# A graph network on one Trainium2 core: three picked tiles instead of two in every step of the first phase

## The chip, the cores and the metric

The kernel runs on one core of a Trainium2 chip. The core has five engines with a queue of instructions each: TensorE (PE in the rows, PEld for its weight loads), VectorE (DVE), ScalarE (ACT), GpSimd (POOL) and SyncE (SP, which here only issues DMAs). They meet through semaphores. The metric is the device time of one execution in microseconds (us), lower is better; the time before is the median of three runs.

## The reference

There are 12500 nodes with 32 channels and 400000 edges, sorted by destination. The first phase of the kernel is the first of four message-passing layers, cut here to what matters:

```python
src, dst = edge_index
x1 = silu(edge_radial @ W1 + b1)        # per edge: 8 -> 64
x2 = silu(x1 @ W2 + b2)                 # 64 -> 64
tpw = x2 @ W3 + b3                      # 64 -> 4 * 8 * 8, four 8x8 matrices per edge
hs_e, hv_e = h[src, :8], h[src, 8:].reshape(-1, 8, 3)
m0 = ALPHA * (einsum('eu,euw->ew', hs_e * sh0, W00) + c * einsum('eui,ei,euw->ew', hv_e, sh1, W110))
m1 = ALPHA * (einsum('eu,ei,euw->ewi', hs_e, sh1, W01) + einsum('eui,euw->ewi', hv_e * sh0, W10))
agg = segment_sum(concat([m0, m1]), dst, n_atoms) / 4
```

Three convolution layers with the same edges follow, then the output; the change does not touch them. What matters below is `h[src]`: the 32 channels of the source node of each edge.

## The kernel before

The edges are cut into 3125 tiles of 128, and 32 tiles make a step; the first phase has 98 steps (0 to 97). In a step, each tile needs its 128 source rows in SBUF (`xg`, two buffers, by the step's parity). There are two ways to get them.

A **gathered** tile costs one indirect DMA that POOL issues (`gather_sources`, line 677), 32 of them in a step without picks. POOL fills quarter `q` (8 tiles) of a buffer once the features of that quarter two steps before are made (`feat_ready`).

A **picked** tile comes from a matrix product on data in SBUF. ACT forms a one-hot matrix of the 128 edges over 7 blocks of 128 windows of 16 nodes (`far`, line 844, 7 instructions; `near`, line 850). PE multiplies it with the node table, split into a high and a low part, into PSUM bank `FIRST_PICK` (`first_pick` and `pick_product`, line 1867, 14 matmuls). DVE selects the one node of the 16 per edge by a multiplication with a column mask and a sum (`first_select`, lines 1321 and 1325). Work for the picks of step i+1 is done in step i. Before the change, tiles 23 and 31 of every step from 5 on are picked, so that POOL issues 30 gathers a step.

The rest of a step runs over eight groups `e` = 0 to 7 of four tiles. For each, in this order:

- PE: a layer of the small network for later groups (`second_layer`, line 1839, at even `e`; `first_layer`, line 1833, at odd `e`), the sums over items of group `e` (`item_sums`, line 1892), the third layer for group `e` + 2 (lines 1852 and 1857). At `e` = 0 also `l0_turn` (line 1815), at `e` = 6 `l0_degrees` (line 1822). After `e` = 7 comes `first_layer` for the next step.
- DVE: at even `e` the features of the next 8 tiles (lines 1353 to 1362), then the products of group `e` (lines 1397 and 1401). After the products of an even `e` > 0, `sum_inputs` (line 1305) reads the one PSUM bank in which PE sums pairs of groups; the last pair's `sum_inputs` stands behind the first features of the next step. The one-hot of the slots (line 1384) and the column mask (`first_columns`, line 1312) stand at `e` = 0, the scan of the step before behind `e` = 3, and in steps 2 to 15 one pass of `count_runs` (line 1332) at the end.

`item_sums` of an even `e` > 0 waits for `sum_inputs` of the pair before (`pair_out`), since there is one bank. The picks' places are written out by hand: the products stand on PE behind groups 1 and 5, the selects on DVE behind groups 4 and 7. ACT has the two activations of each layer (lines 824 and 832) and forms one tile's matrix at the start of a step and one near its end.

SP issues a step's loads in one order, each behind its waits (`l0_loads`): the source indices of step i+1 (once the gathers of step i-1 have landed), the edge data `meta` of step i, the radial inputs `rad` in two halves of four DMAs, the carry flags, and the row numbers of the picks (`row_of`).

Of the kernel before, what the change touches and what calls it, by code (L numbers as in the profile page):

```python
# [49 lines left out]
PICKS = (7, 14, 15, 22, 23, 30, 31)  # L50
FIRST_PICKS = slice(4, 7, 2)
FIRST_AHEAD = 1
FIRST_PRODUCTS = {1: 0, 5: 1}
FIRST_SELECTS = {4: 0, 7: 1}
FOUR = ((0, 0), (0, 1), (1, 0), (1, 1))
# [24 lines left out]
def graph_kernel(nc, nodes, edges, a, out):  # L80
# [32 lines left out]
    with ctx:  # L113
# [32 lines left out]
        assert FORM_FROM % 2 == 0  # L146
        first_tiles = PICKS[FIRST_PICKS]
        FP = len(first_tiles)
        FORMED = FP * (NARROW.steps - 1 - FORM_FROM)
        assert NARROW.steps <= P  # L150
# [218 lines left out]
        def rows_in(path, par, q, phase, twice, late=False):  # L369

            if phase < 0:
                return 0
            whole = 2 * steps_of(path, par)
            if phase == 0 and path.picks:
                left = QUART - sum(QUART * q <= s < QUART * q + QUART for s in first_tiles)
                unpicked = FORM_FROM + 2 * (1 - par)
                if isinstance(twice, int):
                    got = 8 * QUART * min(twice, unpicked) + 8 * left * max(twice - unpicked, 0)
                    padding = (sum(s >= last_tiles(path) and s not in first_tiles
                                   for s in range(QUART * q, QUART * q + QUART))  # L380
                               if twice == whole and (path.steps - 1) % 2 == par else 0)
# [44 lines left out]
        def sync_program(sp, path):  # L426
# [139 lines left out]
            def load_first_picks(s, par):  # L566

                if not isinstance(s, int) or s > FORM_FROM + 2:
                    sp.wait_ge(first_row_hot, FP * (s - FORM_FROM - 2))
                sp.sem_inc(loads_go, 1)  # L570
                sp.dma_start(row_of[:, par, 0:FP, :], pick_rows[ds(s, 1), :]
                             .rearrange("o (k e) -> o k e", e=P)[:, FIRST_PICKS, :].to_broadcast([P, FP, P])
                             ).then_inc(first_row_loaded[par], 16)
# [99 lines left out]
        def pool_program(pool, path):  # L673
# [56 lines left out]
            def first_gathers(i, par, twice):  # L730
# [66 lines left out]
        def scalar_program(act, path):  # L797
# [54 lines left out]
            def l0_step(i, groups, par=0, twice=0, rest=False, ahead=False):  # L852

                two, one = row_hot[:, 0, 0:FIRST_AHEAD], row_hot[:, 1, 0:FP - FIRST_AHEAD]
                coming = row_of[:, 1 - par, FIRST_AHEAD:FP, :]
                after = row_of[:, par, 0:FIRST_AHEAD, :]
                n = i - FORM_FROM
                for f in range(4):
                    if f + 2 < groups:
                        second_layer(i, f + 2)  # L860
                    if ahead and f == 3:
                        act.wait_ge(first_row_loaded[par], 8 * (twice - FORM_FROM))
                        if not isinstance(n, int) or n >= 0:
                            act.wait_ge(first_pick_done, FP * n + FIRST_AHEAD)
                        far(two, after).then_inc(first_form, 1)
                        act.wait_ge(first_form, 2 * n + 3)
                        near(two, FIRST_AHEAD)
                    if f + 3 < groups:
                        first_layer(i, f + 3)
                    if rest and f == 0:  # L870
                        if due(n):
                            act.wait_ge(first_pick_done, FP * n)
                        far(one, coming).then_inc(first_form, 1)
                        act.wait_ge(first_form, 2 * n + 2)
                        near(one, FP - FIRST_AHEAD)

# [204 lines left out]
        def vector_program(dve, path, steps_before):  # L1081
# [226 lines left out]
            first_picked, _ = part(TABLES_AT + NI, (CH, J))  # L1308

            def first_columns(i, par):  # L1310

                v.tensor_tensor(col_hot[:, FP * par:FP * par + FP, :], slot_ids[:].unsqueeze(1).to_broadcast([P, FP, J]),
                                pick_col[:, ds(i + 1, 1), FIRST_PICKS].rearrange("p o k -> p (o k)").unsqueeze(2)
                                .to_broadcast([P, FP, J]), ALU.is_equal).then_inc(first_col_hot, 1)

            def first_select(i, par, k):

                n = FP * (i - FORM_FROM) + k
                dve.wait_ge(first_pick_done, n + 1)
                dve.wait_ge(first_col_hot, i - FORM_FROM + 1)  # L1320
                v.tensor_tensor(first_picked, ps[:, FIRST_PICK, :].rearrange("p (j c) -> p c j", c=CH),
                                col_hot[:, FP * par + k, :].unsqueeze(1).to_broadcast([P, CH, J]), ALU.mult
                                ).then_inc(first_pick_out, 1)
                dve.wait_ge(first_pick_out, 2 * n + 1)
                v.tensor_reduce(xg[:, 1 - par, first_tiles[k], :], first_picked, AX.X, ALU.add
                                ).then_inc(first_pick_out, 1)
                dve.wait_ge(first_pick_out, 2 * n + 2)

# [7 lines left out]

            def l0_step(i, par, twice, prior, with_scan, with_count=False, late=False, picks=False):

# [28 lines left out]
                for q4 in range(4):  # L1367
# [22 lines left out]
                    for e in (2 * q4, 2 * q4 + 1):  # L1390
# [58 lines left out]
            for i in range(2, FORM_FROM + 2):  # L1449
                l0_step(i, i % 2, 2 * (i // 2 + 1), i * per0 + (base0 - SCAN), True, True, late=picks,  # L1450
                        picks=picks and i >= FORM_FROM)
            with dve.Fori((FORM_FROM + 2) // 2, COUNTED // 2) as j:
                l0_step(2 * j, 0, 2 * j + 2, 2 * per0 * j + (base0 - SCAN), True, True, late=picks, picks=picks)
                l0_step(2 * j + 1, 1, 2 * j + 2, 2 * per0 * j + (base0 - SCAN + per0), True, True, late=picks,
                        picks=picks)
            v.nop().then_inc(runs_ready, 1)
            with dve.Fori(COUNTED, whole_pairs(FORM_FROM + 2, STEPS - 1), 2) as i:
                l0_step(i, 0, i + 2, i * per0 + (base0 - SCAN), True, late=picks, picks=picks)
                l0_step(i + 1, 1, i + 2, i * per0 + (base0 - SCAN + per0), True, late=picks, picks=picks)
            for i in range(whole_pairs(FORM_FROM + 2, STEPS - 1), STEPS):  # L1460
                l0_step(i, i % 2, 2 * (i // 2 + 1), i * per0 + (base0 - SCAN), True, late=picks,
                        picks=picks and i + 1 < STEPS)
            steps[0] = base0 - SCAN + STEPS * per0
# [310 lines left out]
        def tensor_program(pe, path):  # L1774
# [95 lines left out]

            def first_pick(i, k):

                n = FP * (i - FORM_FROM) + k
                if isinstance(n, int) and n == 0:
                    pe.wait_ge(pick_ready, 2)
                pe.wait_ge(first_row_hot, n + 1)
                if due(n):
                    pe.wait_ge(first_pick_out, 2 * n - 1)
                hot = row_hot[:, k // FIRST_AHEAD, k % FIRST_AHEAD]
                pick_product(FIRST_PICK, hot, 0).then_inc(first_pick_done, 1)  # L1880

            def l0_step(i, groups, picks=False):

# [14 lines left out]
                for e in range(8):  # L1898
# [15 lines left out]
                    if picks and e in FIRST_PRODUCTS:  # L1914
                        first_pick(i, FIRST_PRODUCTS[e])

# [12 lines left out]
            with pe.Fori(1, FORM_FROM) as i:  # L1929
                l0_step(i, 7)  # L1930
            l0_step(FORM_FROM, 7, bool(path.picks))
# [239 lines left out]
```

## Time and profile before

| | |
|---|---|
| median of 3 runs | 13352.61 us (13350.07 to 13355.64) |
| the profiled execution's own time | 13400.16 us |
| its span, first to last instruction | 13398.3 us |
| mean granted TensorE clock | 0.982 of full |
| busy share: PE, DVE, ACT, POOL | 95%, 80%, 61%, 74% |
| column mask (line 1312), once in each of steps 4 to 96 | 219.6 to 3720.1 us |

Shares of busy time are averages over all four phases, and the ends of matmuls are modelled. The first phase is read by itself: rows of a stretch, of an engine in order of time, and of who waited for whom. `x8` in a row of the timeline says that eight instructions of a line were merged; a bracket gives the idle time before the instruction and what ended it.

### The profile page before, as it was taken

How to read it: one execution, taken by the hardware profiler on the slowest of the kernel's cores; microseconds unless marked ns; L12 is line 12 of the kernel's file. 1: busy time of each engine (PE TensorE's matmuls, PEld its weight loads, DVE VectorE, ACT ScalarE, POOL GpSimd, SP SyncE). 2: the span in 40 equal slices, each digit the busy share in tenths (PEclk: the TensorE clock that was granted, in tenths of full speed). 3: DMA queues.
4: the chain of work that ended last, by engine and by line, in shares of the span. 5: the costliest groups of instructions: out<-in, count | busy, mean ns of one | idle time of the engine just before them, and what ended most of it. 6: DMA issues, size and time to landing. Idle time of an engine off the chain costs nothing.

```text
span 13398.3 us, 251103 instructions
## 1 busy us (share of the span) xinstructions
PE 12753.2 (95%) x78935; PEld 9470.1 (71%) x78935; DVE 10652.3 (80%) x17071; ACT 8114.0 (61%) x15213; POOL 9966.2 (74%) x10358
## 2 busy tenths in 40 slices
PE   7999999999989999999989999999998999999997
PEld 3444444444468888888878888888886888888886
DVE  7988888888877777777777777777777777777777
ACT  2333333333357777777767777777775777777775
POOL 7777777777767777777767777777776777777775
PEclk9999999999999999999999999999999999999998
DMA  2111111111111111111111111111111111111111
GB/s 56 26 26 25 26 26 26 26 25 26 26 43 33 34 35 33 35 33 34 35 43 33 35 34 33 35 33 34 34 33 42 35 33 34 35 33 35 33 34 44
DMA packets 964304, 444.46 MB, mean 33 GB/s; under 512 B 683471, under 2 KB 916908, under 8 KB 963952
## 3 DMA queue, kind: packets, MB, share of 16 engines
q0 software_dynamic: 333568, 183.72, 9.0%
q1 hardware_dynamic: 459608, 230.01, 6.6%
q10 hardware_dynamic: 171032, 29.61, 1.2%
q8 instruction: 42, 0.69, 0.0%
q14 instruction: 54, 0.44, 0.0%
HBM read 405.66 MB, written 36.84 MB: 33 GB/s over the span
## 4 chain that ended last, share of the span: by engine, by line
POOL 70%; issue 24%; DVE 3%; PE 1%; DMA 1%; POOLq 0%; SPq 0%; ACT 0%; DVEq 0%; ACTq 0%
POOL xg L677 69%; DVE big L1401 1%; PE ps L1892 0%; DMA xg<-in_x,idx 0%; POOL big L677 0%; PE ps L1833 0%; DMA big<-in_rad 0%; POOLq L707 0%; PE ps L1857 0%; PE ps L1978 0%; DMA meta_items<-big 0%; SPq L520 0%; DVE big L1397 0%; DMA agg_rows<-rts 0%; POOLq L778 0%
## 5 line engine op out<-in xcount | busy, mean ns | idle before, releaser
L677 POOL DMA_INDIRECT xg<-x_rows,idx x7329 | 7031.4, 959 | 2309.5 <-issue 2233.7
L1867 PE MATMUL ps<-x_high,row_hot 128*128 128x512 f32 (+1 forms) x15636 | 5848.6, 376 | 103.2 <-DVE big L1610 90.9
L1867 PE MATMUL ps<-x_low,row_hot 128*128 128x512 f32 (+1 forms) x15636 | 5556.3, 374 | 0.0
L963 ACT ACTIVATE row_hot<-row_of,window_ids 128x256 fp32r<-128x256 f32 (+1 forms) x8232 | 3195.3, 469 | 1319.2 <-PE ps L1867 1319.2
L1867 PEld LDWEIGHTS ps<-x_high,row_hot 128*128 128x128 f32 x15636 | 2943.8, 188 | 979.8 <-issue 329.6
L677 POOL DMA_INDIRECT xg<-in_x,idx x2941 | 2844.8, 967 | 914.2 <-issue 909.3
L1867 PEld LDWEIGHTS ps<-x_low,row_hot 128*128 128x128 f32 x15636 | 2947.0, 188 | 545.4
L1610 DVE TENSOR_TENSOR big<-ps,col_hot 128x512 f32<-128x512 f32 x2058 | 1413.7, 687 | 1694.8 <-DMA xg<-x_rows,idx 1444.0
L1978 PE MATMUL ps<-big 128*128 128x128 f32 x18816 | 2396.8, 281 | 8.2 <-DVE big L1622 8.2
L1978 PEld LDWEIGHTS ps<-big 128*128 128x128 f32 x18816 | 2202.3, 192 | 11.9 <-DVE big L1622 9.1
L968 ACT ACTIVATE row_hot<-row_hot 128x1792 fp32r<-128x1792 f32 (+1 forms) x1176 | 1777.6, 1512 | 90.6 <-ACT row_hot L963 0.4
L1028 ACT COPY big<-ps 128x1024 f32<-128x1024 f32 x1176 | 1187.7, 1010 | 755.2 <-PE ps L1978 722.0
L1614 DVE TENSOR_REDUCE xg<-big 128x32 f32<-128x512 f32 x2058 | 1412.7, 686 | 70.2
L1622 DVE TENSOR_TENSOR big<-ps,xg 128x1024 f32<-128x1024 f32 x1176 | 1437.9, 1223 | 30.9
L1602 DVE TENSOR_TENSOR big<-big,ps 128x1024 f32<-128x1024 f32 x1176 | 1423.3, 1210 | 0.0
L1401 DVE TENSOR_TENSOR big<-ps,big 128x768 f32<-128x768 f32 x1568 | 1420.0, 947 | 0.0
L824 ACT ACTIVATE big<-ps,b 128x512 f32<-128x512 f32 x392 | 269.8, 688 | 1345.0 <-PE ps L1833 1345.0
L832 ACT ACTIVATE big<-ps,b 128x512 f32<-128x512 f32 x392 | 269.2, 687 | 1110.6 <-PE ps L1839 1110.6
L1892 PE MATMUL ps<-big,onehot 128*32 128x512 f32 x6272 | 881.6, 626 | 60.5 <-DVE big L1401 52.5
L1857 PE MATMUL ps<-w,big 64*128 64x256 f32 x6272 | 824.8, 383 | 0.0
L1857 PEld LDWEIGHTS ps<-w,big 64*128 64x128 f32 x6272 | 610.4, 191 | 82.5
L1833 PE MATMUL ps<-big,w 128*128 128x512 f32 x784 | 466.6, 678 | 204.0 <-DMA big<-in_rad 201.9
(169 smaller groups left out, 9070.0 us busy)
## 6 DMA issues: line engine op xcount, KB each, us to landing
row_of<-pick_rows SPq DMA_DIRECT2D x294, 448.0 KB
xg<-x_rows,idx POOLq DMA_INDIRECT x7329, 2.4
xg<-in_x,idx POOLq DMA_INDIRECT x2941, 2.4
carry<-carry_items SPq DMA_DIRECT2D x392, 48.0 KB
agg_rows<-rts ACTq DMA_DIRECT2D x294, 64.0 KB
meta<-in_coord_t SPq DMA_DIRECT2D x294, 48.0 KB
big<-in_rad SPq DMA_DIRECT2D x784, 16.0 KB
row_of<-pick_rows SPq DMA_DIRECT2D x93, 128.0 KB
```

The lines of the kernel that those rows point to most:

```text
L677: return nc.gpsimd.indirect_dma_start(out=dst_tile, out_offset=None, in_=table, in_offset=bass.IndirectOffsetOnAxis(ap=index, axis=0))
L963: far = nc.scalar.activation(hot[:, :, b, :], row_of[:, par, ks.start:ks.stop, :], ACT.Abs, bias=window_ids[:, b:b + 1], scale=-1.0)
L968: nc.scalar.activation(hot, hot.bitcast(F32), ACT.Relu, bias=1.0, scale=-1.0).then_inc(row_hot_ready, len(ks))
L1028: nc.scalar.copy(layer.S[:, par, :, n * ch:n * ch + n, :].rearrange("p k n s -> p n k s"), ps[:, two, :].rearrange("p b (n k s) -> p (b n) ...
L1401: made = v.tensor_tensor(pr[:, h, :, 1:4], tpw[:, h, 1].unsqueeze(2).to_broadcast(every), four[:, h, :, 1:4].unsqueeze(3).to_broadcast(eve ...
L1602: v.tensor_tensor(layer.bm[:, ch % 4], hat_outer[:, its].rearrange("p n c b -> p n (c b)").unsqueeze(3) .to_broadcast([P, tiles, 16, count ...
L1610: v.tensor_tensor(picked, ps[:, 5 + (PK * par + k) % 2, :].rearrange("p (j c) -> p c j", c=CH), col_hot[:, k, :].unsqueeze(1).to_broadcast ...
L1614: v.tensor_reduce(xg[:, par, path.picks[k], :], picked, AX.X, ALU.add).then_inc(pick_out, 1)
L1622: v.tensor_tensor(layer.xm[:, ch % 4], hat_low[:, its].unsqueeze(3).to_broadcast([P, tiles, GROUP, CH]), xg[:, par, its, :].unsqueeze(2).t ...
L1857: tr = nc.tensor.matmul(both[:, h, :, j, :], h2_s[rows[h], f % 2, at:at + P], w3[rows[h], :].rearrange("p (t x) -> p t x", t=2), start=Fal ...
L1867: tr = nc.tensor.matmul(ps[:, bank, 0:wide], hot[:, b, :], x_part[:, b * ROW:b * ROW + wide], start=(b == begin and n == 0), stop=(b == WB ...
L1978: tr = nc.tensor.matmul(ps[:, 2 * (ch % 2) + r // (tiles // 2), at:at + wide], layer.xm[:, ch % 4, r].rearrange("p a c -> p (a c)"), layer ...
```

## The change

Tile 15 is picked beside tiles 23 and 31, so that POOL issues 29 gathers a step. The products move on PE behind groups 2, 4 and 6, the first two selects on DVE behind groups 4 and 6, and the third select behind group 0 of the next step. ACT forms two tiles' matrices near the end of a step and one at its start. In SP's loads, the radial inputs are issued ahead of `meta`. The semaphores count in units of 6 per step instead of one per pick, and PE's loop holds two steps instead of one.

```diff
-FIRST_PICKS = slice(4, 7, 2)
-FIRST_AHEAD = 1
-FIRST_PRODUCTS = {1: 0, 5: 1}
-FIRST_SELECTS = {4: 0, 7: 1}
+FIRST_PICKS = (slice(2, 7, 2), slice(2, 7, 2))
+UNITS = 6
+FIRST_PRODUCTS = {2: {1: 0, 5: 1}, 3: {2: 0, 4: 1, 6: 2}}
+FIRST_SELECTS = {2: {4: 0, 7: 1}, 3: {4: 0, 6: 1}}
+FIRST_LATE = {2: {}, 3: {0: 2}}
...
-                load_meta(i, par, 0 if early and i < 2 else i - 1, sh_table, 5, META, in_frame)
                 load_radials(i, 0)
                 load_radials(i, 1)
+                load_meta(i, par, 0 if early and i < 2 else i - 1, sh_table, 5, META, in_frame)
...
-                gather_sources(a["x"], 0, par, twice, free, padded if last else STEP, first_tiles if late else ())
+                gather_sources(a["x"], 0, par, twice, free, padded if last else STEP, first_tiles[par] if late else ())
...
-                two, one = row_hot[:, 0, 0:FIRST_AHEAD], row_hot[:, 1, 0:FP - FIRST_AHEAD]
+                now, then = 1 - par, par
+                two, one = row_hot[:, 0, 0:AHEAD_OF[then]], row_hot[:, 1, 0:FP[now] - AHEAD_OF[now]]
...
             def first_select(i, par, k):
-                n = FP * (i - FORM_FROM) + k
-                dve.wait_ge(first_pick_done, n + 1)
+                unit, n = UNIT[1 - par], i - FORM_FROM
+                dve.wait_ge(first_pick_done, UNITS * n + unit * (k + 1))
...
-                        if picks and e in FIRST_SELECTS:
-                            first_select(i, par, FIRST_SELECTS[e])
+                        if picked and e in FIRST_LATE[FP[par]]:
+                            first_select(i - 1, 1 - par, FIRST_LATE[FP[par]][e])
+                        if picks and e in FIRST_SELECTS[FP[1 - par]]:
+                            first_select(i, par, FIRST_SELECTS[FP[1 - par]][e])
...
-                if due(n):
-                    pe.wait_ge(first_pick_out, 2 * n - 1)
+                if due(n) or k:
+                    pe.wait_ge(first_pick_out, 2 * UNITS * n + 2 * unit * k - (unit if k else UNIT[par]))
...
-            with pe.Fori(FORM_FROM + 1, STEPS - 1) as i:
-                l0_step(i, 7, bool(path.picks))
+            with pe.Fori(FORM_FROM + 2, whole_pairs(FORM_FROM, STEPS - 1), 2) as i:
+                l0_step(i, 7, 0, picks)
+                l0_step(i + 1, 7, 1, picks)
```

The engines' orders show what these tables of numbers do. The first place is PE from the item sums of group 1 to those of group 2 (line 1892 before, 1902 in the change). Before:

```order
L1892 MATMUL ps<-big,onehot 32x512 [waits prod_ready1]
...
L1852 MATMUL ps<-row_hot,ones_r 128x512 [waits prod_ready1]
...
L1857 MATMUL ps<-w,big 128x2x128 x4
...
L1867 MATMUL ps<-x_high,row_hot 128x512 [waits first_pick_out]
...
L1867 MATMUL ps<-x_low,row_hot 128x64
L1839 MATMUL ps<-big,w 128x512 [waits h1_act1]
L1892 MATMUL ps<-big,onehot 32x512 [waits pair_out0,prod_ready2]
```

And in the change:

```order
L1902 MATMUL ps<-big,onehot 32x512 [waits prod_ready1]
...
L1861 MATMUL ps<-row_hot,ones_r 128x512 [waits prod_ready1]
...
L1866 MATMUL ps<-w,big 128x2x128 x4
L1848 MATMUL ps<-big,w 128x512 [waits h1_act1]
L1902 MATMUL ps<-big,onehot 32x512 [waits pair_out0,prod_ready2]
...
L1866 MATMUL ps<-w,big 128x2x128 x4
...
L1876 MATMUL ps<-x_high,row_hot 128x512 [waits first_pick_out]
```

The product of a pick (its first and last matmul are shown before) stood ahead of group 2's sums and now stands behind them and behind the third layer of group 4. A line of dots stands for rows that are left out.

The second place is DVE from the column mask to the first `sum_inputs` of the step (line 1305 before, 1309 in the change). Before:

```order
L1312 TENSOR_TENSOR col_hot<-slot_ids,pick_col 128x32
L1397 TENSOR_TENSOR big<-ps,big 128x64x8 [waits tpw_ready0]
L1397 TENSOR_TENSOR big<-ps,big 128x64x8 [waits tpw_ready1]
L1401 TENSOR_TENSOR big<-ps,big 128x32x24 x2
L1353 TENSOR_TENSOR big<-xg,meta 128x8x8 [waits x_in_even1]
L1397 TENSOR_TENSOR big<-ps,big 128x64x8 [waits tpw_ready2,feat_ready1]
L1305 TENSOR_REDUCE big<-ps 128x32 [waits part_ready,pair_done0]
```

And in the change:

```order
L1319 TENSOR_TENSOR col_hot<-slot_ids,pick_col 128x48
L1404 TENSOR_TENSOR big<-ps,big 128x64x8 [waits tpw_ready0]
L1328 TENSOR_TENSOR big<-ps,col_hot 128x512 [waits first_col_hot]
L1332 TENSOR_REDUCE xg<-big 128x32 [waits first_pick_out]
L1404 TENSOR_TENSOR big<-ps,big 128x64x8 [waits tpw_ready1,first_pick_out]
L1408 TENSOR_TENSOR big<-ps,big 128x32x24 x2
L1404 TENSOR_TENSOR big<-ps,big 128x64x8 [waits tpw_ready2,feat_ready1]
L1309 TENSOR_REDUCE big<-ps 128x32 [waits part_ready,pair_done0]
```

The two instructions of a select now stand between the products of groups 0 and 1, ahead of `sum_inputs`.

The third place is SP's loads of one step in the loop, before:

```order
L493 DMA idx<-in_src_t 128x32
L500 ISA [waits meta_used]
L500 DMA meta<-meta_items 128x32
L502 DMA meta<-in_sh_t 128x128
L520 ISA [waits h1_ready1]
L520 DMA big<-in_rad 8x4x128
L511 DMA carry<-carry_items 128x3x32
L571 DMA row_of<-pick_rows 128x2x128
```

And in the change:

```order
L496 DMA idx<-in_src_t 128x32
L523 ISA [waits h1_ready1]
L523 DMA big<-in_rad 8x4x128
L503 ISA [waits meta_used]
L503 DMA meta<-meta_items 128x32
L505 DMA meta<-in_sh_t 128x128
L514 DMA carry<-carry_items 128x3x32
L574 DMA row_of<-pick_rows 128x3x128
```

The eight radial DMAs (one is shown) stand ahead of `meta`, and the last load has three tiles instead of two.

## Rows read from the trace of the kernel before

**Rows 1.** The page's part 4: the chain that ended last, share by engine.
```profile
POOL 70%; issue 24%; DVE 3%; PE 1%; DMA 1%; POOLq 0%; SPq 0%; ACT 0%; DVEq 0%; ACTq 0%
```

**Rows 2.** Groups of instructions, POOL, 1000 to 3000 us: count, busy, mean ns, idle.
```profile
L677 POOL DMA_INDIRECT xg<-in_x,idx x1577 | 1519.7, 964 | 481.0 <-issue 477.6 <-DVE big L1362 3.4
```

**Rows 3.** Line 1312, once a step: durations, first and last start, us.
```profile
L1312 DVE TENSOR_TENSOR col_hot<-slot_ids,pick_col x93: 176/184/189, 219.6 to 3720.1; 128x32 f32<-128x32 f32 x93
```

**Rows 4.** Who waited for whom, 1000 to 3000 us: total, times, longest.
```profile
DVE big L1305 <- PE ps L1892: 210.1, 98, 5.2
...
PE ps L1833 <- DMA big<-in_rad: 105.0, 46, 3.6
```

**Rows 5.** Busy time by engine in stretches; two whole steps are the last rows.
```profile
core 0: us, PE busy (x) PEld busy (x) DVE busy (x) ACT busy (x) POOL busy (x), PEclk, DMA share, GB/s
...
1000.00:2000.00 1000.00, 927.79 (x5213) 445.24 (x5212) 857.17 (x1552) 320.09 (x679) 759.54 (x789) 0.97 0.15 26
...
2009.90:2051.26 41.36, 37.22 (x198) 17.56 (x199) 32.72 (x60) 12.23 (x26) 31.30 (x34) 0.92 0.17 25
2051.26:2086.29 35.03, 34.25 (x199) 16.67 (x199) 32.46 (x60) 12.23 (x26) 26.80 (x28) 1.00 0.15 27
```

**Rows 6.** PE busy and granted clock behind the wait in the longer step.
```profile
2026.90:2031.00 4.10, 3.81 (x10) 0.50 0.36 45
```

**Rows 7.** PE in order of time: the longer step's wait, then the shorter step.
```profile
2027.19 2.07 PE L1833 MATMUL ps<-big,w 128*128 128x512 f32 x2 [3.36 <-DMA big<-in_rad]
...
2051.26 1.12 PE L1839 MATMUL ps<-big,w 128*128 128x512 f32 x2 [0.78 <-ACT big L824]
...
2058.80 0.50 PE L1867 MATMUL ps<-x_high,row_hot 128*128 128x512 f32 x1
...
2061.79 1.10 PE L1839 MATMUL ps<-big,w 128*128 128x512 f32 x2
2062.83 1.06 PE L1892 MATMUL ps<-big,onehot 128*32 128x512 f32 x8
...
2078.15 1.10 PE L1839 MATMUL ps<-big,w 128*128 128x512 f32 x2
...
2082.09 1.06 PE L1892 MATMUL ps<-big,onehot 128*32 128x512 f32 x8
...
2084.38 1.12 PE L1833 MATMUL ps<-big,w 128*128 128x512 f32 x2
2086.29 1.13 PE L1839 MATMUL ps<-big,w 128*128 128x512 f32 x2 [0.78 <-ACT big L824]
```

**Rows 8.** DVE in order of time, the select in two steps and the shorter step.
```profile
2045.37 0.27 DVE L1353 TENSOR_TENSOR big<-xg,meta 128x64 f32<-128x64 f32 x1 [0.63 <-DVE xg L1325]
...
2058.09 0.68 DVE L1305 TENSOR_REDUCE big<-ps 128x32 f32<-128x512 f32 x1
...
2068.19 0.68 DVE L1321 TENSOR_TENSOR big<-ps,col_hot 128x512 f32<-128x512 f32 x1
...
2069.62 0.69 DVE L1397 TENSOR_TENSOR big<-ps,big 128x512 f32<-128x512 f32 x1
...
2083.30 0.69 DVE L1305 TENSOR_REDUCE big<-ps 128x32 f32<-128x512 f32 x1 [1.63 <-PE ps L1892]
```

**Rows 9.** SP's queue in order of time: loads of the longer step.
```profile
2022.84 0.35 SPq L500 DMA_DIRECT2D meta<-meta_items  x1
...
2024.08 3.67 SPq L520 DMA_DIRECT2D big<-in_rad  x8
```

**Rows 10.** ACT, 4000 to 5000 us: forming two tiles' matrices in a later phase.
```profile
4004.03 2.89 ACT L963 ACTIVATE row_hot<-row_of,window_ids 128x256 fp32r<-128x256 f32 x7
```

**Rows 11.** ACT, groups by shape, 4000 to 5000 us: the instruction behind those seven.
```profile
L968 ACT ACTIVATE row_hot<-row_hot 128x1792 fp32r<-128x1792 f32 x95 | 161.2, 1697 | 8.7
```

**Rows 12.** DVE in order of time: the counting pass of steps 6 and 7.
```profile
332.16 3.48 DVE L1332 TENSOR_SCALAR_CACHE_REDUCE big<-root,half_ids 128x3136 f32<-128x3136 f32 x1 [0.19 <-DVE xg L1325]
...
369.05 3.48 DVE L1332 TENSOR_SCALAR_CACHE_REDUCE big<-root,half_ids 128x3136 f32<-128x3136 f32 x1 [0.18 <-DVE xg L1325]
```

More of the change, by code:

```diff
@@ L146, in graph_kernel @@
         assert FORM_FROM % 2 == 0
-        first_tiles = PICKS[FIRST_PICKS]
-        FP = len(first_tiles)
-        FORMED = FP * (NARROW.steps - 1 - FORM_FROM)
+        first_tiles = [PICKS[own] for own in FIRST_PICKS]
+        FP = [len(tiles) for tiles in first_tiles]
+        AHEAD_OF = [n - 1 for n in FP]
+        UNIT = [UNITS // n for n in FP]
+        FORMED = UNITS * (NARROW.steps - 1 - FORM_FROM)
         assert NARROW.steps <= P
@@ L374, in rows_in @@
             if phase == 0 and path.picks:
-                left = QUART - sum(QUART * q <= s < QUART * q + QUART for s in first_tiles)
+                left = QUART - sum(QUART * q <= s < QUART * q + QUART for s in first_tiles[par])
                 unpicked = FORM_FROM + 2 * (1 - par)
@@ L378, in rows_in @@
                     got = 8 * QUART * min(twice, unpicked) + 8 * left * max(twice - unpicked, 0)
-                    padding = (sum(s >= last_tiles(path) and s not in first_tiles
+                    padding = (sum(s >= last_tiles(path) and s not in first_tiles[par]
                                    for s in range(QUART * q, QUART * q + QUART))
@@ L568, in load_first_picks @@
                 if not isinstance(s, int) or s > FORM_FROM + 2:
-                    sp.wait_ge(first_row_hot, FP * (s - FORM_FROM - 2))
+                    sp.wait_ge(first_row_hot, UNITS * (s - FORM_FROM - 2))
                 sp.sem_inc(loads_go, 1)
-                sp.dma_start(row_of[:, par, 0:FP, :], pick_rows[ds(s, 1), :]
-                             .rearrange("o (k e) -> o k e", e=P)[:, FIRST_PICKS, :].to_broadcast([P, FP, P])
+                sp.dma_start(row_of[:, par, 0:FP[par], :], pick_rows[ds(s, 1), :]
+                             .rearrange("o (k e) -> o k e", e=P)[:, FIRST_PICKS[par], :].to_broadcast([P, FP[par], P])
                              ).then_inc(first_row_loaded[par], 16)
@@ L852, in l0_step @@
             def l0_step(i, groups, par=0, twice=0, rest=False, ahead=False):
-                two, one = row_hot[:, 0, 0:FIRST_AHEAD], row_hot[:, 1, 0:FP - FIRST_AHEAD]
-                coming = row_of[:, 1 - par, FIRST_AHEAD:FP, :]
-                after = row_of[:, par, 0:FIRST_AHEAD, :]
+                now, then = 1 - par, par
+                two, one = row_hot[:, 0, 0:AHEAD_OF[then]], row_hot[:, 1, 0:FP[now] - AHEAD_OF[now]]
+                coming = row_of[:, now, AHEAD_OF[now]:FP[now], :]
+                after = row_of[:, then, 0:AHEAD_OF[then], :]
                 n = i - FORM_FROM
@@ L863, in l0_step @@
                         if not isinstance(n, int) or n >= 0:
-                            act.wait_ge(first_pick_done, FP * n + FIRST_AHEAD)
+                            act.wait_ge(first_pick_done, UNITS * n + UNIT[now] * AHEAD_OF[now])
                         far(two, after).then_inc(first_form, 1)
                         act.wait_ge(first_form, 2 * n + 3)
-                        near(two, FIRST_AHEAD)
+                        near(two, UNIT[then] * AHEAD_OF[then])
                     if f + 3 < groups:
@@ L871, in l0_step @@
                         if due(n):
-                            act.wait_ge(first_pick_done, FP * n)
+                            act.wait_ge(first_pick_done, UNITS * n)
                         far(one, coming).then_inc(first_form, 1)
                         act.wait_ge(first_form, 2 * n + 2)
-                        near(one, FP - FIRST_AHEAD)
+                        near(one, UNIT[now] * (FP[now] - AHEAD_OF[now]))
             def l0_rows(i):
@@ L1335, in count_runs, with l0_step @@
                     dve.wait_ge(runs_counted, i - 1)
-            def l0_step(i, par, twice, prior, with_scan, with_count=False, late=False, picks=False):
+            def l0_step(i, par, twice, prior, with_scan, with_count=False, late=False, picks=False, picked=False):
                 dve.wait_ge(meta_loaded[par], 2 * loads(path, par, 0, twice))
@@ L1450, in vector_program @@
                 l0_step(i, i % 2, 2 * (i // 2 + 1), i * per0 + (base0 - SCAN), True, True, late=picks,
-                        picks=picks and i >= FORM_FROM)
+                        picks=picks and i >= FORM_FROM, picked=picks and i > FORM_FROM)
             with dve.Fori((FORM_FROM + 2) // 2, COUNTED // 2) as j:
-                l0_step(2 * j, 0, 2 * j + 2, 2 * per0 * j + (base0 - SCAN), True, True, late=picks, picks=picks)
+                l0_step(2 * j, 0, 2 * j + 2, 2 * per0 * j + (base0 - SCAN), True, True, late=picks, picks=picks, picked=picks)
                 l0_step(2 * j + 1, 1, 2 * j + 2, 2 * per0 * j + (base0 - SCAN + per0), True, True, late=picks,
-                        picks=picks)
+                        picks=picks, picked=picks)
             v.nop().then_inc(runs_ready, 1)
             with dve.Fori(COUNTED, whole_pairs(FORM_FROM + 2, STEPS - 1), 2) as i:
-                l0_step(i, 0, i + 2, i * per0 + (base0 - SCAN), True, late=picks, picks=picks)
-                l0_step(i + 1, 1, i + 2, i * per0 + (base0 - SCAN + per0), True, late=picks, picks=picks)
+                l0_step(i, 0, i + 2, i * per0 + (base0 - SCAN), True, late=picks, picks=picks, picked=picks)
+                l0_step(i + 1, 1, i + 2, i * per0 + (base0 - SCAN + per0), True, late=picks, picks=picks, picked=picks)
             for i in range(whole_pairs(FORM_FROM + 2, STEPS - 1), STEPS):
                 l0_step(i, i % 2, 2 * (i // 2 + 1), i * per0 + (base0 - SCAN), True, late=picks,
-                        picks=picks and i + 1 < STEPS)
+                        picks=picks and i + 1 < STEPS, picked=picks)
             steps[0] = base0 - SCAN + STEPS * per0
@@ L1869, in pick_product, with first_pick, l0_step @@
                 return tr
-            def first_pick(i, k):
-                n = FP * (i - FORM_FROM) + k
-                if isinstance(n, int) and n == 0:
+            def first_pick(i, par, k):
+                unit, n = UNIT[1 - par], i - FORM_FROM
+                if isinstance(n, int) and n == 0 and k == 0:
                     pe.wait_ge(pick_ready, 2)
-                pe.wait_ge(first_row_hot, n + 1)
-                if due(n):
-                    pe.wait_ge(first_pick_out, 2 * n - 1)
-                hot = row_hot[:, k // FIRST_AHEAD, k % FIRST_AHEAD]
-                pick_product(FIRST_PICK, hot, 0).then_inc(first_pick_done, 1)
-            def l0_step(i, groups, picks=False):
+                pe.wait_ge(first_row_hot, UNITS * n + unit * (k + 1))
+                if due(n) or k:
+                    pe.wait_ge(first_pick_out, 2 * UNITS * n + 2 * unit * k - (unit if k else UNIT[par]))
+                ahead = AHEAD_OF[1 - par]
+                hot = row_hot[:, k // ahead, k % ahead]
+                pick_product(FIRST_PICK, hot, 0).then_inc(first_pick_done, unit)
+            def l0_step(i, groups, par=0, picks=False):
                 def item_sums(e):
@@ L1913, in l0_step @@
                         l0_degrees(i)
-                    if picks and e in FIRST_PRODUCTS:
-                        first_pick(i, FIRST_PRODUCTS[e])
+                    products = FIRST_PRODUCTS[FP[1 - par]]
+                    if picks and e in products:
+                        first_pick(i, par, products[e])
                 if groups == 7:
@@ L1930, in tensor_program @@
                 l0_step(i, 7)
-            l0_step(FORM_FROM, 7, bool(path.picks))
-            with pe.Fori(FORM_FROM + 1, STEPS - 1) as i:
-                l0_step(i, 7, bool(path.picks))
+            picks = bool(path.picks)
+            for i in range(FORM_FROM, FORM_FROM + 2):
+                l0_step(i, 7, i % 2, picks)
+            with pe.Fori(FORM_FROM + 2, whole_pairs(FORM_FROM, STEPS - 1), 2) as i:
+                l0_step(i, 7, 0, picks)
+                l0_step(i + 1, 7, 1, picks)
+            for i in range(whole_pairs(FORM_FROM, STEPS - 1), STEPS - 1):
+                l0_step(i, 7, i % 2, picks)
             l0_step(STEPS - 1, 4)
```

22 lines of the change are left out of this document (12 added, 10 removed).

## The prediction

> **What bounds the kernel now.** I read the chain of waits first. POOL and its issue time hold 94% of it [rows 1], so look at POOL's gathers in the first phase: 1577 in 2000 us, 0.96 us busy each, and all other time put down to issue, with 3.4 us of waiting for DVE [rows 2]. POOL works without a pause. A gather costs 2000 / 1577 = 1.27 us, 30 of them 38.05 us, and that is the step: the column mask runs 93 times from 219.6 to 3720.1 us, 92 periods of 38.05 us [rows 3].
>
> Next, how much room do the others have? The table of waits shows PE waiting 105 us for radial inputs and DVE 210 us for PE [rows 4], in some 52.6 steps (1577 / 30). The stretch shows PE 93% and DVE 86% busy [rows 5]. An average hides what matters, so I took two neighbouring steps, from one line 1839 at a step's start to the next. The longer lasts 41.36 us: PE waits 3.36 us for radials [rows 7], and its clock is then granted at 0.50 (the lower level, 1.2 GHz) for some 4 us [rows 6]. The shorter has no such wait and lasts 35.03 us at clock 1.00, PE busy for 34.25 us of it and idle for 0.78 us behind ACT at its start [rows 5, 7]. So PE's own step is 35.03 us; POOL holds it to 38.05 on average, through SP: the radials are issued behind the index load, which waits for gathers. PE's room is 38.05 - 35.03 = 3.02 us a step, DVE's larger: in the shorter step it waits 1.63 us for PE [rows 8], so it needs 33.40.
>
> **The change part by part.** *One gather fewer*: 29 x 1.27 = 36.8 us of POOL a step. This is a gain only if PE and DVE can follow.
>
> *One product more on PE*, 93 steps. A product runs from line 1867 at 2058.80 to the next line at 2061.79, 2.99 us [rows 7]. Nothing covers it but the wait for radials: 35.03 + 2.99 = **38.02 us**. PE is now the slower engine, by 1.2 us over POOL, and at the pace POOL had before. The room of 3.02 us is used up.
>
> *One select more on DVE*: 2068.19 to 2069.62, 1.43 us [rows 8]; 33.40 + 1.43 = 34.83 us of work, below PE's 38.02, hence nothing by the sum. But its place counts. Item sums of group 2 wait for the first sum_inputs. In the shorter step that ends at 2058.09 + 0.68 = 2058.77 [rows 8], and the item sums start at 2062.83 [rows 7]: 4.06 us of slack. Both sides hang on the same event, the last item sums of the step before, for which DVE waited 1.63 us. The change takes the product (2.99) out from ahead of group 2 and puts the late select (1.43) on DVE's side: 4.06 - 2.99 - 1.43 = -0.36. PE now waits there, 0.36 us plus the passing of a semaphore. From PE to DVE that takes 0.15 us: item sums end at 2082.09 + 1.06, line 1305 starts at 2083.30 [rows 7, 8]. From DVE to PE no row shows it; between 0 and 0.15 I take 0.09, so **0.45 us** together, with bounds of 0 (DVE may start earlier than it did) and 1.08 (0.45 plus the 0.63 us by which the instruction behind a select started late at 2045.37 [rows 8]). Behind PE's wait stand group 2's sums, the third layer of group 4 and the product, and DVE waits for the latter two later, with time to spare: 38.02 + 0.45 = **38.47 us**.
>
> Here the Trainium skill speaks against the step that decides. Its page "Perfetto Trace Analysis", section "Identifying the Most-Contended Engine", says that matmul busy time misjudges TensorE since matmuls are pipelined, and that weight-load busy time shows the headroom. In the shorter step weight loads are busy for 16.67 of 35.03 us [rows 5], so by it a product of 2.99 us would fit and the sum would be POOL's. The trace does not agree: PE's step has one gap of 0.78 us, and the 14 matmuls of a product hold up the next line by 2.99 us. I go by that.
>
> *Radials first on SP.* Eight radial DMAs go ahead of two meta DMAs, so they start 1.24 us earlier (2024.08 - 2022.84 [rows 9]). While POOL held PE this would not change the pace, only PE's lag behind POOL, once by 1.2 us; with PE slower than POOL the index loads run ahead and the wait for radials (2.0 us a step, rows 4) ends anyway, and with it the half clock. That is already in the 35.03. Queued behind the radials' wait for PE (h1_ready) are now meta, carry and row_of, later by some 3.7 us of issue [rows 9], and the next index load. Meta is used at the next step's first features, most of a step later: nothing. If that cover were gone, DVE would lose those 3.7 us. The row_of load of three tiles instead of two has no row here; it lies between 0 and the whole issue of 3.67 us for eight radials, and is used most of a step later: nothing.
>
> *ACT* forms two tiles near the step's end: 2.89 + 1.70 = 4.6 us [rows 10, 11], between the activation behind line 1839 (2078.15) and that behind line 1833 (2084.38). The third product now lies between the two, so 6.2 + 3.0 = 9.2 us are there for 4.6 + 0.7 of work: nothing; if the product moved away again, 0.9 us would still be left. The wider column mask adds half of 0.18 us at most [rows 3]; the longer loop body on PE has its branch in the 0.78 us idle, and I give both nothing.
>
> *Steps 4 to 15* also have the counting pass on DVE. Two of its starts lie 36.89 us apart without a wait for PE [rows 12]; with the third select 38.32. That is 0.15 under 38.47, and DVE cannot use all of a step. Between 0 and 0.85 us more I take 0.45, 12 times: +5 us.
>
> **Sum:** 93 x (38.47 - 38.05) = +39, +5, -1: **+43 us**. The sum is made against the profiled execution (13400.16 us), which is 47.5 us, 0.36%, above the median. I add it to the median: 13352.6 + 43 = 13396 us. If the profiler lengthens the gathers but not the matmuls, up to 13 us (0.36% of 3500 us) come on top.
>
> **The rivals.** *B, not slower: PE binds, without the new wait.* It decides if DVE reaches the first sum_inputs 0.45 us earlier than its rows say. Then 93 x (38.02 - 38.05) = -3, and with what the counting steps add, 0: **13353 us**. For it: 0.36 us is the difference of larger numbers. Against: both sides start from the same event and no row varies by more than some tenths.
>
> *C, faster: POOL stays the bound.* PE hides the product as if its gaps were wider than they look, and gathers set the step: 92 x 1.27 = -117 us, **13236 us**. It is what the rule of the Trainium skill's page "Perfetto Trace Analysis" would give. For it: PE waited in the table of waits. Against: the shorter step's single gap; PE would have to lose 1.2 us of work a step.
>
> *D, slower still: the late gap.* The 0.63 us gap behind a select [rows 8] recurs in the late select, on the path. 93 x 1.05 + 5 = +103: **13456 us**. For: it stands in about half the steps before. Against: in the shorter step the instruction behind the select came at once.
>
> *E: the clock.* The new wait brings the half clock each step. The longer step cost 41.36 - 35.03 - 3.36 = 2.97 us beyond its wait, 93 times: +319, **13672 us**. Against: 0.78 us of idling left the clock at 1.00 [rows 5].
>
> **How the numbers follow.** Forecast 0.52, B 0.22, C 0.05, D 0.18, E 0.03. The predicted time is the forecast's. About 0.2% (27 us) is what a measurement can tell. Faster is C: 0.05. Same is B and the low end of the forecast (a wait under 0.3 us), 0.05: 0.27. Slower is the rest: 0.68. The range goes from B, less 13 us for its unknowns, to D with the profiler's 13 us: 13340 to 13470; C, E and the far ends of the others, under 0.2, are left out.
>
> **What would show it.** In the profile after: POOL idle between gathers, waiting for features; no wait of PE for radials, clock 1.00 in the first phase; a step of 38.5 us between two column masks; PE waiting some 0.4 us for line 1309 at group 2; ACT's forming off the path. The forecast is wrong if the step is under 37.5 us, if PE still waits for radials, or if POOL remains without a pause.

## The result, and the profile after

The changed kernel takes 13424.28 us (median of 5 runs, 13418.75 to 13426.34) where the kernel before takes 13352.61 us (5 runs): +71.7 us, ratio 1.0052, 95% interval 1.0040 to 1.0065. It is slower, as forecast, inside the stated range, and by more than the 43 us of the sum. The time alone does not tell the forecast from rival D: it lies 28 us above the one (13396 us) and 32 us below the other (13456 us). The rows that follow decide between them.

The chain of waits of the changed kernel, share by engine:

```profile
POOL 53%; issue 20%; PE 18%; DVE 9%; DMA 0%; POOLq 0%; DVEq 0%; ACT 0%; SPq 0%; ACTq 0%
```

POOL and its issue held 94% of the chain before [rows 1] and hold 73% now. PE and DVE together rose from 4% to 27% of the span, and the first phase, up to the next phase's first gather at 3901.0 us, is 29% of it: in that phase the chain has changed hands. POOL's gathers, 1000 to 3000 us, show the same from its side:

```profile
L680 POOL DMA_INDIRECT xg<-in_x,idx x1508 | 1435.6, 952 | 564.6 <-issue 446.8 <-DVE big L1369 117.8
```

POOL issued 1508 gathers in 2000 us instead of 1577 and waited 117.8 us for DVE's features (line 1369), against 3.4 us before [rows 2]. Who waited for whom in the same stretch, changed kernel (total us, times, longest):

```profile
DVE big L1309 <- PE ps L1902: 183.8, 104, 3.3
...
PE ps L1848 <- ACT big L827: 40.4, 52, 0.8
...
PE ps L1902 <- DVE big L1309: 28.7, 52, 0.6
```

PE waits for nothing but ACT at a step's start, 0.78 us, and, once in each of 52 steps, `sum_inputs` (line 1309): 28.7 / 52 = 0.55 us. The 105 us of waiting for radial inputs [rows 4] are gone. Busy time by engine (PE, PEld, DVE, ACT, POOL, then the granted clock, DMA share, GB/s) in a stretch, changed kernel:

```profile
1000.00:2000.00 1000.00, 965.49 (x5505) 502.52 (x5502) 881.92 (x1586) 353.69 (x676) 718.76 (x756) 1.00 0.15 27
```

The clock is 1.00 instead of 0.97 [rows 5], PE is busy for 97% of the time, and the step is longer all the same. One step of the changed kernel on PE, in order of time, from line 1848 at its start to the next:

```profile
2004.82 1.13 PE L1848 MATMUL ps<-big,w 128*128 128x512 f32 x2 [0.78 <-ACT big L827]
...
2014.05 1.07 PE L1902 MATMUL ps<-big,onehot 128*32 128x512 f32 x8 [0.56 <-DVE big L1309]
...
2016.33 0.50 PE L1876 MATMUL ps<-x_high,row_hot 128*128 128x512 f32 x1
...
2019.32 1.10 PE L1842 MATMUL ps<-big,w 128*128 128x512 f32 x2
...
2043.34 1.12 PE L1848 MATMUL ps<-big,w 128*128 128x512 f32 x2 [0.78 <-ACT big L827]
```

The step is 2043.34 - 2004.82 = 38.52 us. A product takes 2019.32 - 2016.33 = 2.99 us, as it did [rows 7], and the 0.56 us stand at group 2. On DVE in that step the place is to be seen:

```profile
2001.83 0.69 DVE L1309 TENSOR_REDUCE big<-ps 128x32 f32<-128x512 f32 x1 [3.33 <-PE ps L1902]
...
2005.59 0.68 DVE L1328 TENSOR_TENSOR big<-ps,col_hot 128x512 f32<-128x512 f32 x1
...
2007.09 0.69 DVE L1404 TENSOR_TENSOR big<-ps,big 128x512 f32<-128x512 f32 x1
...
2013.22 0.68 DVE L1309 TENSOR_REDUCE big<-ps 128x32 f32<-128x512 f32 x1
```

The late select takes 1.50 us (2005.59 to 2007.09), and behind it `sum_inputs` ends at 2013.90; PE's group 2 starts at 2014.05. DVE itself has 3.33 us to spare in the step: it is late in one place only, and PE stands at that place.

ACT's forming of two tiles beside its activations, and SP's loads, changed kernel:

```profile
2034.06 2.90 ACT L847 ACTIVATE row_hot<-row_of,window_ids 128x256 fp32r<-128x256 f32 x7
2037.05 1.70 ACT L853 ACTIVATE row_hot<-row_hot 128x1792 fp32r<-128x1792 f32 x1
2042.60 0.69 ACT L827 ACTIVATE big<-ps,b 128x512 f32<-128x512 f32 x1 [3.85 <-PE ps L1842]
```

```profile
2010.38 1.66 SPq L523 DMA_DIRECT2D big<-in_rad  x4
...
2015.54 0.34 SPq L496 DMA_DIRECT2D idx<-in_src_t  x1
2030.33 1.71 SPq L523 DMA_DIRECT2D big<-in_rad  x4
```

ACT is done 3.85 us before its next activation can start. An index load goes out 15 us ahead of the first radial half that follows it in SP's order, and a half now waits for PE to free its buffer: in 1000 to 3000 us SP waits for PE 104 times, twice a step, 1600.9 us in all.

### The profile page after: what moved, and what is told of

It reads as the page before. It is cut to its first block, busy times and chain, and to the rows that moved or that the text cites. A ratio compares the mean times of both kernels' runs of the same rounds, so it can differ in the third digit from the quotient of the medians.

```text
span 13421.7 us, 254927 instructions
## 1 busy us (share of the span) xinstructions
PE 12941.6 (96%) x80237; PEld 9697.9 (72%) x80237; DVE 10774.9 (80%) x17257; ACT 8241.2 (61%) x15213; POOL 9815.3 (73%) x10265
## 4 chain that ended last, share of the span: by engine, by line
POOL 53%; issue 20%; PE 18%; DVE 9%; DMA 0%; POOLq 0%; DVEq 0%; ACT 0%; SPq 0%; ACTq 0%
POOL xg L680 52%; PE ps L1876 6%; PE ps L1902 4%; DVE big L1408 3%; PE ps L1866 3%; PE ps L1861 1%; PE ps L1848 1%; PE ps L1842 1%; DVE xg L1332 1%; DVE big L1309 1%; DVE big L1404 1%; DVE big L1328 0%; PE ps L1831 0%; DVE onehot L1391 0%; DVE big L1339 0%
## 5 line engine op out<-in xcount | busy, mean ns | idle before, releaser
L1876 PE MATMUL ps<-x_high,row_hot 128*128 128x512 f32 (+1 forms) x16287 | 6082.2, 375 | 72.5 <-DVE big L1619 58.0
L1876 PE MATMUL ps<-x_low,row_hot 128*128 128x512 f32 (+1 forms) x16287 | 5785.1, 374 | 0.0
L1876 PEld LDWEIGHTS ps<-x_high,row_hot 128*128 128x128 f32 x16287 | 3066.1, 188 | 969.0 <-issue 329.9
L680 POOL DMA_INDIRECT xg<-in_x,idx x2848 | 2727.6, 958 | 1032.2 <-issue 849.2
L1876 PEld LDWEIGHTS ps<-x_low,row_hot 128*128 128x128 f32 x16287 | 3069.4, 188 | 568.8
L827 ACT ACTIVATE big<-ps,b 128x512 f32<-128x512 f32 x392 | 269.6, 688 | 1835.5 <-PE ps L1842 1835.5
L2021 PE MATMUL ps<-big,w_taps 128*32 128x256 f32 x9408 | 630.8, 386 | 3.4 <-ACT big L1032 3.3
L1861 PEld LDWEIGHTS ps<-row_hot,ones_r 64*128 64x128 f32 x1568 | 146.5, 184 | 661.6 <-issue 661.6
```

Of the source, the lines that this page charges most:

```text
L680: return nc.gpsimd.indirect_dma_start(out=dst_tile, out_offset=None, in_=table, in_offset=bass.IndirectOffsetOnAxis(ap=index, axis=0))
L1876: tr = nc.tensor.matmul(ps[:, bank, 0:wide], hot[:, b, :], x_part[:, b * ROW:b * ROW + wide], start=(b == begin and n == 0), stop=(b == WB ...
```

## The experiments

Nine more kernels were run, the change and the kernel before once more among them. Eight are in two groups of four, each group on one chip together with the kernel before, whose median was 13340.0 us (24 runs) in the first and 13382.3 us (9 runs) in the second; the ninth is the kernel before with a profile, at the end of this section. Ratios compare across groups, microseconds do not. Edits are shown against the changed kernel, that of the doubled product against the kernel before. The last column of the table is worked out from the first and last column mask in each trace, divided by 92. The profiled execution need not be like the others: that of the high part took 13221.2 us, its other three 13253.1 to 13263.4; that of the change with meta first took 13412.6 us, its other four 13442.2 to 13444.9.

| kernel | ratio to before, 95% interval | step, us |
|---|---|---|
| the change, first measurement | 1.0052 (1.0040 to 1.0065) | 38.64 |
| the change, second group | 1.0044 (1.0030 to 1.0058) | 38.67 |
| third select behind group 2 | 1.0028 (1.0017 to 1.0038) | 38.26 |
| two picks, new load order and loop | 0.9998 (0.9989 to 1.0007) | 37.86 |
| three and two picks by turns | 0.9955 (0.9941 to 0.9968) | 37.27 |
| before, one product issued twice | 1.0023 (1.0014 to 1.0032) | 38.18 |
| the change, high part only | 0.9906 (0.9891 to 0.9921) | 36.61 |
| the change, meta first | 1.0046 (1.0032 to 1.0059) | 38.65 |
| three and two picks, meta first | 0.9951 (0.9937 to 0.9964) | 37.29 |

**One product more in the kernel before.** This prices the product by itself, with gathers, selects and loads untouched.

```diff
                 hot = row_hot[:, k // FIRST_AHEAD, k % FIRST_AHEAD]
+                if k == 0:
+                    pick_product(FIRST_PICK, hot, 0)
                 pick_product(FIRST_PICK, hot, 0).then_inc(first_pick_done, 1)
```

> The kernel before with the first product of a pick issued twice into the same bank (the second overwrites the first), 30 gathers, nothing else changed. Theory (PE's step without waits is 35.03 us, a product 2.99 us, together 38.02, just POOL's pace): 13352 to 13365 us, and in the trace PE hardly waits for radials any more. Rival 1 (PE's waits are no room, since they end in a chain): up to 93 x 2.99 = 278 us more, 13630 us. Rival 2 (PE has much room behind its busy time): 13352 us with waits for radials as before.

Measured: 13371.0 us against 13340.0, ratio 1.0023. All that PE waited for in 1000 to 3000 us of this kernel:

```profile
PE ps L1839 <- ACT big L824: 41.2, 53, 0.8
```

The waits for radial inputs are gone, and the 0.78 us behind ACT are all that is left. POOL does not pause in this stretch either (1581 gathers, no wait for DVE), so the two engines are nearly level in it. That PE sets the step is read from its evenness: seven periods between column masks up to 2292 us are 37.96 to 37.99 us each (38.02 was worked out), where two neighbouring steps of the kernel before lasted 41.36 and 35.03 us [rows 5]. Busy time in the same stretch, columns as above:

```profile
1000.00:3000.00 2000.00, 1958.77 (x11164) 1007.42 (x11162) 1709.78 (x3107) 643.74 (x1368) 1518.54 (x1581) 1.00 0.13 26
```

PE is busy for 98% of it at full clock. The product costs 31 us and not 278, so PE's waits were room, and the product filled it. The 31 us lie above the 0 to 13 that were expected. POOL's pace on this chip was 37.86 us (the two-picks kernel), not 38.05, and the steps with the counting pass are longer: the eleven periods that follow the first one have a mean of 39.57 us, against 37.61 in the two-picks kernel, which makes 22 of the 31 us. What lengthens them was not taken apart.

**The high part alone.** Here PE is relieved instead.

```diff
-            def pick_product(bank, hot, begin):
+            def pick_product(bank, hot, begin, parts=2):
...
-                    for n, x_part in enumerate((x_high, x_low)):
+                    for n, x_part in enumerate((x_high, x_low)[:parts]):
...
-                pick_product(FIRST_PICK, hot, 0).then_inc(first_pick_done, unit)
+                pick_product(FIRST_PICK, hot, 0, 1).then_inc(first_pick_done, unit)
```

> The changed kernel with every product of the first phase made from the high part of the node table alone (7 matmuls instead of 14; the low part is left out there, the later layers keep both). Theory (PE is what took the gain): PE's step without waits is 35.03 - 2 x 2.99 + 3 x 1.5 = 33.5 us, POOL's 29 gathers set the step again, 92 x 1.25 = 115 us less than before; waits of PE for radial inputs come back and POOL has no pause. Rival (DVE's third select or SP's order holds the step up): less than half of that gain, 13290 us or more where before is 13340.

Measured: ratio 0.9906, by medians 129 us less than before (13253.5 against 13382.3), where 115 were worked out; the runs spread over 42 us, so the 14 us between say nothing. POOL and PE in 1000 to 3000 us:

```profile
POOL xg L680 <- issue: 483.4, 1586, 0.3
...
PE ps L1842 <- DMA big<-in_rad: 69.7, 43, 2.6
PE ps L1902 <- DVE big L1309: 43.6, 77, 1.0
```

POOL has no pause, the step is 36.61 us on average, and PE waits for radials again. The whole gain of a gather less arrives as soon as PE has time, with the third select, the late place, ACT's two tiles and the order of loads all in. Waits at line 1309 are there too, 77 of 0.57 us on average, and do not keep the gain away, since POOL sets the step here.

**The third select behind group 2.**

```diff
-FIRST_LATE = {2: {}, 3: {0: 2}}
+FIRST_LATE = {2: {}, 3: {2: 2}}
```

> The changed kernel with the third select behind group 2 of the next step (after sum_inputs) instead of behind group 0. Theory (PE sets the step, and the late select ahead of sum_inputs adds the wait of 0.55 us that the trace shows at group 2): the wait goes, the step falls from 38.52 to 37.97 us, 93 x 0.55 = 51 us less than the change, about 13373 us. Rival (DVE's work sets the step, or the wait only moves to another place): 13424 us as the change, within 10 us.

Measured: 13377.5 us against 13340.0, ratio 1.0028; the change has 1.0044 to 1.0052, so 0.16 to 0.24%, 21 to 32 us, came back, not 51. PE in one step of this kernel, all of its waits:

```profile
2064.32 1.13 PE L1848 MATMUL ps<-big,w 128*128 128x512 f32 x2 [0.78 <-ACT big L827]
...
2082.82 1.06 PE L1902 MATMUL ps<-big,onehot 128*32 128x512 f32 x8 [0.17 <-DVE big L1309]
2102.45 1.12 PE L1848 MATMUL ps<-big,w 128*128 128x512 f32 x2 [0.78 <-ACT big L827]
```

The wait at group 2 is gone, and 0.17 us of it stand at group 4: the select has moved behind one `sum_inputs` and ahead of the next. The step is 38.13 us. Both are right in part: by the trace the theory for 0.39 us of the step, the rival for 0.17.

**Two picks with the rest of the change.** This leaves only the order of loads, the units of the semaphores and PE's loop of two steps.

```diff
-FIRST_PICKS = (slice(2, 7, 2), slice(2, 7, 2))
+FIRST_PICKS = (slice(4, 7, 2), slice(4, 7, 2))
```

> The changed kernel with two picked tiles (23 and 31) in every step, so 30 gathers, the old places of products and selects, but radial inputs issued first and PE's loop over two steps. Theory (both of these cost and bring nothing, POOL sets the step): 13352 us, within 10 us of before. Rival (the loss of the change comes from SP's new order or PE's longer loop): part or all of the 72 us stands here, 13375 to 13425 us.

Measured: 13337.1 us against 13340.0, ratio 0.9998. Nothing that these edits cost or bring can be measured.

**Meta first in the changed kernel, and the change itself beside it.**

```diff
+                load_meta(i, par, 0 if early and i < 2 else i - 1, sh_table, 5, META, in_frame)
                 load_radials(i, 0)
                 load_radials(i, 1)
-                load_meta(i, par, 0 if early and i < 2 else i - 1, sh_table, 5, META, in_frame)
```

> The changed kernel with the old order of SP's loads, meta ahead of the radial inputs. Theory (PE sets the step and does not wait for radials at all): as the change, within 10 us. Rival 1 (radials first brings what it was meant to, 1.24 us a step): up to 115 us slower than the change. Rival 2 (meta behind the radials is what holds DVE up): faster than the change by 20 us or more.

> The change itself, on the same chip as the others of this call: 0.52% above before, as measured (0.40 to 0.65%).

Measured: 13442.8 and 13441.2 us against 13382.3. The order of loads makes no difference where PE sets the step. The change repeated its loss, 1.0044.

**Three and two picks by turns.** The tables of the change already take a number of picks for each parity.

```diff
-FIRST_PICKS = (slice(2, 7, 2), slice(2, 7, 2))
+FIRST_PICKS = (slice(2, 7, 2), slice(4, 7, 2))
```

> The changed kernel with three picked tiles in even steps and two in odd ones, 29.5 gathers on average. Theory (PE's room of 3.02 us a step holds one product in two steps, and POOL sets the pace): 0.5 x 1.25 us less a step, 93 x 0.62 = 58 us less than before, about 13295 us. Rival (a step with three picks costs 38.5 us and the steps between cannot make it up, since PE and DVE meet in every group): 13352 to 13390 us.

Measured: 13280.5 us against 13340.0, ratio 0.9955: 59.5 us less than before, where 58 were worked out. It beats both kernels. Its POOL and PE in 1000 to 3000 us:

```profile
POOL xg L680 <- issue: 478.1, 1569, 0.3
...
PE ps L1842 <- DMA big<-in_rad: 15.7, 21, 1.5
...
POOL xg L680 <- DVE big L1369: 5.5, 18, 0.3
```

POOL hardly waits, and PE still has a little room, 15.7 us of waiting for radials in some 54 steps. Steps of 35.6 and 38.7 us follow one another, and POOL, which has two buffers, waits for DVE only 5.5 us in all: it sees little but their mean.

**The same with meta first.** Both edits above together.

> Three picks in even steps and two in odd ones, with the old order of SP's loads, meta ahead of the radial inputs. Theory (POOL sets the pace there and the order moves only PE's lag behind it, once by 1.2 us): as the mixed kernel, 0.45% under before, within 10 us. Rival (the mixed kernel needs the earlier radials, since PE has 0.9 us of room left a step and 1.24 us are lost in the steps in which it waits): half or more of the gain is gone, 0.2% under before or worse.

Measured: 13320.0 us against 13382.3, ratio 0.9951. Issuing radials first is not needed here either.

**The kernel before once more.** Two things in the first traces did not fit. The profiled execution of before lies 47.5 us above its unprofiled runs, that of the change at their median (13423.56). And the later phases, whose code is the same, last longer in the trace of before. The first phase's successor, gathers from `x_rows`, in before and after (last numbers: first and last start):

```profile
L677 POOL DMA_INDIRECT xg<-x_rows,idx x7329: 943/947/3191, 3842.6 to 13282.0; - x199
```

```profile
L680 POOL DMA_INDIRECT xg<-x_rows,idx x7329: 940/944/3162, 3901.0 to 13305.9; - x199
```

The same 7329 gathers take 9439.4 us in one and 9404.9 in the other, 34.5 us apart.

> The kernel before once more, with a profile. The profiled execution before the prediction took 13400 us where its unprofiled runs took 13353. Theory (the pace of a gather differs by some 0.3% between chips and executions, and all stretches that POOL sets stretch with it): the time of this run and the spacing of its gathers move together, 13340 to 13400 us at 1.248 to 1.253 us each. Rival (the profile itself slows POOL by 0.36%): the profiled run lies 40 us or more above the unprofiled runs on the same chip again.

Measured: 13355.7 us with the profile, 13346.1 without on the same chip, one execution each. The profile does not add 40 us; in the four kernels of the first group, too, the profiled execution lies among the others. The column mask of this run, and its gathers of the next phase:

```profile
L1312 DVE TENSOR_TENSOR col_hot<-slot_ids,pick_col x93: 177/182/185, 219.0 to 3706.5; 128x32 f32<-128x32 f32 x93
```

```profile
L677 POOL DMA_INDIRECT xg<-x_rows,idx x7329: 940/945/3174, 3829.2 to 13235.2; - x199
```

The first phase's step is 3487.5 / 92 = 37.91 us here and 38.05 in the trace that the prediction was made from [rows 3]. For one of 30 gathers that is 1.264 and 1.268 us, above the 1.248 to 1.253 that were expected, but time and spacing did move together. What sets that pace in an execution was not found out.

## Why the prediction was right, and where its size was off

*POOL bounds the step before, PE the step after.* Right, and shown from both sides: the doubled product alone brings PE's step to 37.98 us and ends its waits for radial inputs; with the products halved, POOL's 29 gathers set 36.61 us.

*PE's step is 35.03 + 2.99 + 0.45 = 38.47 us.* Measured 38.52. The product is 2.99 as read. The new wait is 0.56 instead of 0.45: the slack of -0.36, 0.15 for the semaphore (DVE ends at 2013.90, PE starts at 2014.05), where 0.09 was taken, and a late select of 1.50 us, where 1.43 was read, come to 0.58. With the 35.03 as read the parts would give 38.58; the 0.06 us between that and 38.52 were not looked into.

*DVE's third select costs nothing by its work, something by its place.* Right: DVE waits 3.33 us in the step, and moving the select brought back 0.16 to 0.24% of the time. That the place behind group 2 would be free, as the experiment expected, was wrong; 0.17 us of the wait went on to the next `sum_inputs`.

*Radials first, row_of, ACT, the longer loop: nothing.* Right. Order and loop were tried without the third pick (two picks, 0.9998), the order twice more (meta first). `row_of` of three tiles and ACT's two tiles are not in the two-picks kernel; in the change the load takes 0.38 us of issue, 0.40 before, and ACT is done 3.85 us early.

*Steps with the counting pass: 0.45 us more.* In the changed kernel the eleven periods from 264.55 to 693.72 us have a mean of 39.02 us, 0.50 above the 38.52 of the later ones.

*The clock.* It stayed at 1.00 with two gaps of 0.78 and 0.56 us a step; rival E did not come.

*The sum, +43 us.* This is the step that failed in size: the term 93 x (38.47 - 38.05). Its second number came from a profiled execution with slow gathers. The second trace of before has 37.91 us, and 92 x 0.14 = 13 us. Its first number is a steady step, while 38.05 is a mean over all periods. In the change the first period lasts 44.55 us, 6 us above the steady 38.52 and not made good later, and 0.05 us more in each steady step adds some 4. So the masks stand 3555.1 - 3487.5 = 67.6 us further apart than in the second trace of before, where the sum had 39 + 5. The -1 of the sum, presumably PE's lag of 1.2 us, does not show. A term that the sum did not have is the way from the last mask to the first gather of the next phase, 3901.0 - 3775.1 = 125.9 us against 3829.2 - 3706.5 = 122.7. That gather starts 3901.0 - 3829.2 = 71.8 us later, and the gathers behind it last as long in both, 9404.9 and 9406.0 us. The prediction did name the first error, as up to 13 us more if the profiler lengthened the gathers; by the run with a profile it was the execution, not the profiler.

*The rivals.* B and D differ from the forecast by the wait of one place. The trace shows it at 0.56 us, not at B's 0, and the instruction behind the late select follows at once, without the late gap that gave D 1.08. C fell: PE did not hide a product, and in the doubled kernel the 0.78 us behind ACT were the only wait that it had left. The Trainium skill (page "Perfetto Trace Analysis", section "Identifying the Most-Contended Engine") has TensorE's headroom judged by MFU, which was not worked out here, and by the busy time of weight loads. For the latter the trace does not agree: weight loads were busy for 1007 of 2000 us in the doubled kernel, and the 0.78 us a step would not have held another product of 2.99. The length of a step without waits was the measure that held here.

## What to carry to other kernels

Before work is moved from a bound engine to one that waits, look for a single step in which the other engine does not wait. Its length estimates that engine's floor, and the mean step less that floor its room. Here the floor was 35.03 us, and one product of 2.99 us more brought the step to 37.98. The room at the old pace was 3.02 us, so the product just fitted there, but the change aimed at a step of 36.8 us, and at that step the room is 1.8 us. With half of the work moved, three and two picks by turns, half of the saving came, 0.45%. Find also what the receiving engine's neighbours must finish first: an operation with time to spare in the step can still be late at the one place where a single buffer changes hands.

## What the runs showed that was not expected

The pace of indirect gathers is not the same from execution to execution: the busy mean in the later phases was 959 ns in the first trace of before and 955 ns in the second, and where gathers set the step the program moved with them (13400 and 13356 us). The change shows both sides in two traces: behind the first phase, which PE sets with steps of 38.64 and 38.67 us, the next phase's first gather comes at 3901.0 and 3901.5 us, while its later gathers, of 955 and 957 ns, last 9404.9 and 9420.9 us. So a ratio between a kernel that POOL sets and one that PE sets can change with the execution; the 1.0052 and 1.0044 here lie inside each other's intervals and do not show it. Chip and execution were not told apart.
